# A vision-transformer block on one core: the up-projection as seven block products, attention ahead of it

## The chip, the cores and the metric

One core of one Trainium2 chip. The metric is the device time of one execution in microseconds; lower is better. All arrays are laid out on the host before the launch; the kernel itself is one program for TensorE (PE), VectorE (DVE), ScalarE (ACT), GpSimd (POOL) and SyncE (SP), which only issues transfers. Each engine has its own instruction queue and waits on semaphores. SBUF holds 128 partitions; matmuls write into eight PSUM banks of 128 x 512 float32.

## What is computed

1024 tokens (4 images of 256 patches of 64 pixels) of 512 channels:

```python
h = tok(blocks, x)                       # distance of each patch to 512 blocks
h = h + attn(layernorm(h))               # 16 heads of 32, relu(q), relu(k), linear attention, w_proj, bias
# feed-forward:
up_w, down_w = sign(up_weight), sign(down_weight)         # 2048 x 512 and 512 x 2048
hidden = relu(einsum('bsd,hd->bsh', layernorm(h), up_w) * up_scale)
out = einsum('bsh,dh->bsd', hidden, down_w) * down_scale * output_scale
h = h + out
```

Weights of the feed-forward are only signs. Scaling by the positive reciprocal deviation of the layer norm is moved behind the relu and the down-projection, so the up-projection reads the centred tokens alone.

## The kernel before

**Precision.** A float32 operand is cut into a high half (`_hi`, type fp32r, rounded on writing) and a low half (`_lo`, what is left of it); signs are exact in one. So each product with a sign matrix takes two matmuls per 128 channels, and one with two real operands takes three (`three`, L219).

**Front (to about 23 us of the profile).** Block distances (L785, L786), products of the block table with `w_qkv` (`centred`, L760: `M` 0 to 2, 8 matmuls each), and the layer norm's scales. Then units in an order written out by hand, one list for each engine (`pe_order` L155, `act_order` L158, `dve_order` L160, `pool_order` L162): `kq` i makes 512 columns of keys or queries; `G` and `VK` i the key-value product of image i; `out`, `aT`, `proj`, `x`, `xT` i the output, its transpose, the projection, the centred tokens and their transpose for tile i of 128 tokens. `held` (L178) names the units whose PSUM banks must have been read before a unit may write; `bank` (L164) gives the banks. On VectorE `xa` i (`features`, L612) makes three instructions from SBUF alone (product, cast, subtraction), `sqa` one product of `uft` with itself and a sum. On GpSimd `bias` adds to `h_sb` and `wp` (L362) splits the projection weight: `wp_hi`, then `wp_lo`, 2048 columns each, behind a wait for `xa_done` 2, since the buffers overlap.

**Feed-forward.** 1024 tokens are two chunks of 512. For a chunk there are 16 steps over hidden tiles of 128: `up` (L789) takes 8 matmuls of 512 columns (4 channel tiles, two halves of x) into bank 0 or 1; ScalarE's `relu` (L432) reads it into `hid`; VectorE casts it (`hid_hi`, L629) and subtracts (`hid_lo`, L631); `down` (L799) takes 8 matmuls (4 token tiles, two halves) that add into four banks. ScalarE makes the signs: `sign_up` (L425) and `sign_down` (L429), both anew for each chunk. `up` runs two steps ahead of `down`. Attention of tiles 4 to 7 stands between the first ten steps of chunk 0 (`side`, L186). The last four down steps of chunk 1 are taken tile by tile (`last_down`, L937), so that scaling and storing of a tile can start early.

**After a chunk.** VectorE scales the sums (`scale_sums`, L633), GpSimd (chunk 0, L379) or VectorE (chunk 1, L740) adds `h_sb`, SP stores.

**Transfers.** All in SP's queue: `w_qkv`, `w_proj`, then behind `m_done` 3 the up weights as four loads of 1 MB, behind `vk_done` 4 the down weights, at the end the outputs.

Of the kernel before, what the change touches and what calls it, by code (L numbers as in the profile page):

```python
# [16 lines left out]
ST = HID // P  # L17
CH = 4 * P
# [11 lines left out]
def vit_tower(nc, uf_t, uf_tok, blocks, blocks_t, w_qkv, w_proj, b_proj, w_up, w_down, up_scale, down_scale,  # L30
# [12 lines left out]
    with ExitStack() as ctx:  # L43
# [8 lines left out]
        def sem(name):  # L52
# [32 lines left out]
        t_copy = sb("t_copy", [P, 2, C])  # L85
# [20 lines left out]
        ld_up = [sem(f"ld_up{i}") for i in range(4)]  # L106
# [25 lines left out]
        t_done, th_done, tl_done = sem("t_done"), sem("th_done"), sem("tl_done")  # L132
        tc_done, tp_done = sem("tc_done"), sem("tp_done")
# [26 lines left out]
        dve_order = steps("scale1 low1 kq0 xa0 kq1 kq2 kq3 xa1 sqa0 VK0 kq8 kq9 VK1 kq10 kq11 out0 out1 aT0 out2 aT1 "  # L160
                          "proj0 VK2 out3 aT2 proj1 aT3 VK3 proj2 xT0 proj3 xT1 out4 xT2 xT3 out5 aT4")
        pool_order = steps("wp0 bias4 bias5 bias6 bias7")  # L162

        bank = {("kq", 4): (5,), ("kq", 5): (4,), ("kq", 6): (7,), ("kq", 7): (0,), ("G", 0): (1,), ("kq", 8): (2,),  # L164
# [3 lines left out]
                ("out", 2): (0, 1), ("aT", 1): (6,), ("kq", 15): (2,), ("proj", 0): (3,), ("out", 3): (1, 2),  # L168
# [21 lines left out]
        ffn = [("up", 0), ("up", 1)] + [(kind, s + (kind == "up") * 2) for s in range(10) for kind in ("down", "up")]  # L190
        for step, more in zip(ffn, side + [[("rs", 0)]]):
            for mine in (pe_order, act_order, dve_order, pool_order):
                mine += [step] + more

        def turn(mine, key):

            return [k for k in mine if k[0] in ("aT", "xT")].index(key)

        by_pool = [("xT", 4), ("xT", 5), ("xT", 6)]
        by_vector = [key for key in dve_order if key[0] in ("aT", "xT") and key not in by_pool]  # L200
        h_bank = [0, 1, 2, 7]

        def low_half(key):

            return (tp_done, by_pool.index(key) + 1) if key in by_pool else (tl_done, by_vector.index(key) + 1)

        def read_out(key):

            kind, i = key
            if kind in ("aT", "xT"):  # L210
                return (tc_done, by_pool.index(key) + 1) if key in by_pool else low_half(key)
            return {"kq": (kq_lo, k_tile(i) + 1) if is_k(i) else (kq_hi, i + 1), "M": (m_dup, 4) if i == 1 else (v_done, 1),
                    "G": (g_out, i + 1), "VK": (vk_full, i + 1), "out": (att_done, 2 * (i + 1)),
                    "proj": (h2_done, i + 1)}[kind]
# [777 lines left out]
```

## Time and profile before

| | before |
|---|---|
| median of 3 runs | 198.42 us (198.06 to 198.66) |
| the profiled execution | 198.32 us |
| its span, first to last instruction | 196.3 us |
| granted TensorE clock, mean | 0.995 |

Shares of the page that matter beside these: DMA moved 16.13 MB at a mean of 82 GB/s; GpSimd is busy to about 40 us and rarely after.

How to read it: a row of the timeline is an instruction with its start, its duration, its engine and line, the tiles that it writes and reads, and in brackets the idle time before it with its releaser. Matmuls overlap: a row of 0.39 us stands for 0.23 us of TensorE's time, the distance to the next start. On ScalarE and VectorE, too, the next start can lie a little before the end of a row. A chain piece is what the end of the program waited for.

### The profile page before, as it was taken

The numbers are of one execution on the slowest core, as the hardware profiler recorded it, in microseconds if no ns is written. First come the engines' busy times: TensorE is split into PE (matmuls) and PEld (weight loads), VectorE is DVE, ScalarE is ACT, GpSimd is POOL, SyncE is SP. The second block draws the span as 40 slices with busy tenths as digits, with TensorE's granted clock in tenths as the row PEclk, the third lists the DMA queues.
The fourth block names the chain that finished last, engine by engine and source line by source line (L and its number), as shares of the span: only waits on it lengthen the run. The fifth ranks groups of instructions, "written<-read, shape, count | busy, mean of one in ns | idle before, by whom it ended". The sixth has DMA issues, their size and how long they took to land.

```text
span 196.3 us, 2655 instructions
## 1 busy us (share of the span) xinstructions
PE 190.7 (97%) x904; PEld 154.7 (79%) x904; DVE 105.5 (54%) x227; ACT 94.8 (48%) x168; POOL 35.2 (18%) x49
## 2 busy tenths in 40 slices
PE   7999999999999999999999999999999999999991
PEld 7566578888899887888878888888888888888680
DVE  5897958367577354664462562334752422422674
ACT  4476765342567264464461753644634634535600
POOL 7487069700000002002003000002610000000000
PEclk9999999999999999999999999999999999999998
DMA  5995099300896000000000000000220000000013
GB/s 132 369 386 184 1 336 386 138 0 5 297 354 258 3 0 0 0 3 0 0 2 0 0 0 3 0 0 0 107 107 0 0 0 0 0 0 0 5 75 139
DMA packets 8954, 16.13 MB, mean 82 GB/s; under 512 B 1264, under 2 KB 1264, under 8 KB 8944
## 3 DMA queue, kind: packets, MB, share of 16 engines
q1 hardware_dynamic: 8864, 15.74, 22.2%
q10 hardware_dynamic: 80, 0.26, 0.5%
q8 instruction: 6, 0.10, 0.2%
q14 instruction: 4, 0.03, 0.1%
HBM read 13.90 MB, written 2.10 MB: 82 GB/s over the span
## 4 chain that ended last, share of the span: by engine, by line
PE 95%; DVE 1%; ACT 1%; issue 1%; POOL 0%; ACTq 0%; POOLq 0%
PE ps L794 28%; PE ps L809 26%; PE ps L897 11%; PE ps L768 5%; PE ps L867 4%; PE ps L885 4%; PE ps L941 3%; PE ps L843 3%; PE ps L853 2%; PE ps L747 2%; PE ps L829 1%; PE ps L785 1%; PE ps L830 1%; PE ps L836 1%; PE ps L786 1%; PE ps L835 1%
## 5 line engine op out<-in xcount | busy, mean ns | idle before, releaser
L794 PE MATMUL ps<-x2t_hi,up_sgn 128*128 128x512 f32 (+1 forms) x136 | 51.2, 381 | 0.0
L794 PE MATMUL ps<-x2t_lo,up_sgn 128*128 128x512 f32 (+1 forms) x136 | 50.7, 377 | 0.0
L434 ACT ACTIVATE hid<-ps,us 128x512 f32<-128x512 f32 x32 | 22.0, 688 | 57.1 <-PE ps L794 57.1
L629 DVE CAST hid_hi<-hid 128x512 fp32r<-128x512 f32 x30 | 13.6, 453 | 57.0 <-ACT hid L434 57.0
L809 PE MATMUL ps<-dn_sgn,hid_hi 128*128 128x512 f32 x112 | 44.0, 393 | 0.0
L809 PE MATMUL ps<-dn_sgn,hid_lo 128*128 128x512 f32 x112 | 43.6, 390 | 0.0
L794 PEld LDWEIGHTS ps<-x2t_hi,up_sgn 128*128 128x128 f32 x136 | 25.6, 188 | 4.6
L794 PEld LDWEIGHTS ps<-x2t_lo,up_sgn 128*128 128x128 f32 x136 | 25.6, 188 | 4.5
L809 PEld LDWEIGHTS ps<-dn_sgn,hid_lo 128*128 128x128 f32 x112 | 21.0, 188 | 4.3
L809 PEld LDWEIGHTS ps<-dn_sgn,hid_hi 128*128 128x128 f32 x112 | 21.0, 188 | 4.3
L631 DVE TENSOR_TENSOR hid_lo<-hid,hid_hi 128x512 fp32r<-128x512 f32 x30 | 21.7, 725 | 1.0
L427 ACT ACTIVATE up_sgn<-up_raw 128x512 fp32r<-128x512 f32 (+1 forms) x32 | 19.9, 624 | 0.0
L430 ACT ACTIVATE dn_sgn<-dn_raw 128x512 fp32r<-128x512 f32 (+1 forms) x30 | 18.7, 623 | 0.0
L371 POOL TENSOR_TENSOR x2t_lo<-t_copy,x2t_hi 128x512 fp32r<-128x512 f32 x3 | 3.9, 1290 | 61.9 <-ACT t_copy L473 61.9
L897 PE MATMUL ps<-wp_hi,at_hi 128*128 128x512 f32 x32 | 13.0, 407 | 0.0
L897 PE MATMUL ps<-wp_lo,at_hi 128*128 128x512 f32 x32 | 12.5, 391 | 0.0
L897 PE MATMUL ps<-wp_hi,at_lo 128*128 128x512 f32 x32 | 12.5, 391 | 0.0
L696 DVE SCALAR_TENSOR_TENSOR h_sb<-ps,sqa,h_sb 128x512 f32<-128x512 f32 x8 | 6.0, 751 | 10.6 <-PE ps L897 10.6
L379 POOL TENSOR_TENSOR h_sb<-scaled,h_sb 128x512 f32<-128x512 f32 x4 | 5.3, 1340 | 33.2 <-DVE scaled L642 33.2
L768 PE MATMUL ps<-w_sb,bc 128*128 128x512 f32 x24 | 11.2, 595 | 0.0
L353 POOL TENSOR_TENSOR h_sb<-h_sb,bp_b 128x512 f32<-128x512 f32 x8 | 10.0, 1283 | 0.1
L467 ACT ACTIVATE at_hi<-ps 128x512 fp32r<-128x512 f32 x8 | 4.8, 596 | 10.6 <-PE ps L885 10.6
(141 smaller groups left out, 262.4 us busy)
## 6 DMA issues: line engine op xcount, KB each, us to landing
up_raw<-w_up SPq DMA_DIRECT2D x4, 1024.0 KB, 10.2
w_sb<-w_qkv SPq DMA_DIRECT2D x6, 512.0 KB, 7.5
dn_raw<-w_down SPq DMA_DIRECT2D x2, 1024.0 KB, 7.1
out<-h_sb SPq DMA_DIRECT2D x8, 256.0 KB, 2.0
dn_raw<-w_down SPq DMA_DIRECT2D x1, 1536.0 KB, 12.2
wp_raw<-w_proj SPq DMA_DIRECT2D x1, 1024.0 KB, 11.6
dn_raw<-w_down SPq DMA_DIRECT2D x1, 512.0 KB, 3.3
uf_raw<-uf_t ACTq DMA_DIRECT2D x1, 256.0 KB, 4.8
```

The lines of the kernel that those rows point to most:

```text
L353: nc.gpsimd.tensor_tensor(h_sb[:, t, :], h_sb[:, t, :], bp_b[:], ALU.add).then_inc(h_bias, 1)
L427: nc.scalar.activation(up_sgn[:, step % 2], up_raw[:, :, bass.ds(c * P, P)], ACT.Sign).then_inc(upsgn_done, 1)
L430: nc.scalar.activation(dn_sgn[:, step % 2], dn_raw[:, c, :], ACT.Sign).then_inc(dnsgn_done, 1)
L434: nc.scalar.activation(hid[:, step % 2, :], ps[:, step % 2, :], ACT.Relu, scale=us[:, bass.ds(c, 1)]).then_inc(relu_done, 1)
L629: nc.vector.tensor_copy(hi, hid[:, slot, :]).then_inc(hidh_done, 1)
L631: nc.vector.tensor_tensor(lo, hid[:, slot, :], hi.bitcast(f32), ALU.subtract).then_inc(hidl_done, 1)
L768: last = mm(ps[:, 4 + i, :], bc[:, t, :], w_sb[:, t, col:col + C], start=(t == 0), stop=(t == CT - 1))
L794: last = mm(ps[:, step % 2, tokens], up_sgn[:, step % 2, t, :], x2t[chunk][part][:, t, tokens], start=(part == 0 and t == 0), stop=(part = ...
L809: last = mm(ps[:, acc_bank[chunk][i], :], half[:, step % 2, i * P:(i + 1) * P], dn_sgn[:, step % 2, :], start=(begin and part == 0), stop= ...
L867: last = mm(o[:, g // 2, g % 2, :], qs[i // TPC][:, g, (i % TPC) * P:(i % TPC + 1) * P], vk[:, b_i % 2, g, :], start=True, stop=True)
L885: last = nc.tensor.transpose(ps[:, bank[kind, i][0], g_cols[g]], src[:, g_cols[g]], ident[:])
L897: last = mm(one_bank((kind, i)), ats[a][:, i % 2, g, :], wps[b][:, g, :], start=(g == 0 and j == 0), stop=(g == CT - 1 and j == 2))
```

## The change

Hidden tiles are taken in pairs (`NP` = 8). For a pair the product has four blocks of 256 channels and 512 tokens: weights A (even tile) and B (odd tile), each with two channel halves, against the two channel halves of the first and second chunk of tokens. The eight block products are replaced by seven (Winograd's form of Strassen's scheme): `pa`, `pb`, `pc`, `pd`, `pe`, `pf`, `pg`, each of 4 matmuls of 512 columns.

- On the weights' side GpSimd makes four sums of signs per pair (`S`: S1 to S4, 256 columns each) from `sga` and `sgb`, the signs that ScalarE makes once per pair instead of once per chunk.
- On the tokens' side, for tiles 4 to 7, T1 to T4 are sums and differences of the two chunks' transposed tokens, which are kept in float32 (`x32`, copied by ScalarE, `xc`). VectorE makes T3 and T2 (`ta`, `tc`), GpSimd T1 and T4 (`tb`, `td`); ScalarE rounds them (`ho`, `he`, `bh`), GpSimd and VectorE subtract (`lo`; `le`, `bl`). The low halves of chunk 0 (`xT`) go to GpSimd.
- `pa`, `pf`, `pe`, `pc` add into one bank one after another; ScalarE reads it between them into `s1`, `s2`, `s4` and last as the result. `pb`, `pg`, `pd` are read by VectorE, which adds `s1`, `s4`, `s2`. Results of chunk 1 are kept in SBUF over the up weights that are no longer needed (`kept`).
- High halves of hidden tiles are made by ScalarE (`ha`, `hb`: relu), low halves by VectorE (maximum with 0, then subtraction).
- All attention comes first; then the pairs, each with two down steps of chunk 0 (`da`, `db`); then the 16 down steps of chunk 1 (`last`), with signs made anew.
- `wp` waits for `m_done` 3 and `u1_lo` 2 instead of `xa_done` 2. Up weights come as eight loads of 0.5 MB, half of them behind `proj_done` and `xt_done` 8; the first two loads of down weights wait for `g_done` 4.

```diff
+        for p in range(NP):
+            if p > 0:
+                pe_order += ([("pf", p), ("pg", p), ("pe", p), ("db", p - 1), ("pc", p)] + [("da", p + 1)] * (p + 1 < NP)
+                             + [("pd", p)])
...
+            if p + 2 < NP:
+                pe_order += [("pa", p + 2), ("pb", p + 2)]
...
                 elif kind == "wp":
                     pool.wait_ge(ld_wp, 16)
-                    pool.wait_ge(xa_done, 2)
+                    pool.wait_ge(m_done, 3)
+                    pool.wait_ge(u1_lo, 2)
...
+            def product(bank, weights, y_hi, y_lo, start=False):
+
+                for k in range(2):
+                    for part, y in enumerate((y_hi, y_lo)):
+                        last = mm(ps[:, bank, :], weights(k), y[:, k, :], start=(start and k == 0 and part == 0),
+                                  stop=(k == 1 and part == 1), skip_group_check=True)
+                return last
...
+                elif kind == "pf":
+                    pe.wait_ge(s1_done, i + 1)
+                    pe.wait_ge(s_done, 4 * i + 4)
+                    if i == 0:
+                        pe.wait_ge(le_done, TPC)
...
+                elif kind == "pe":
+                    pe.wait_ge(s2_done, i + 1)
+                    product(a_bank[i % 2], lambda k: combos[i % 2][:, S1, k, :], z_hi[:, T1], z_lo[:, T1]).then_inc(pe_done, 1)
```

The new orders from the last projections on:

```
PE    ... proj5 xT4 aT7 proj6 xT5 proj7 xT6 pa0 pb0 xT7 pa1 pb1 da0 pf0 pg0 pe0 da1 pc0 pd0
ACT   ... xc5 x6 bh5 ho5 he5 xc6 x7 pa0 xc7 ho6 ha0 he6 pa1 he7 ho7 bh6 ha1 pf0 da1 bh7 pe0
DVE   ... proj6 ta5 tc5 le4 proj7 le5 ta6 tc6 pb0 ta7 tc7 ha0 le6 le7 pb1 bl4 bl5 bl6 ha1 bl7 pg0
POOL  wp0 S0 bias4 bias5 bias6 bias7 xT2 xT1 xT0 xT3 tb4 td4 lo4 tb5 td5 lo5 tb6 td6 tb7 td7 lo6 lo7
```

At the front VectorE's order is `scale1 low1 kq0 kq1 xa0 kq2 kq3 sqa0 xa1 VK0`, TensorE's `M2 kq4 kq5 kq6 G0 kq7 G1 kq8 VK0 kq9 VK1 kq10 out0`. In `last` k from 4 on, ScalarE's sign waits for `es_used` k - 3, raised when `last` k - 4 has left.

## Rows read from the trace of the kernel before

**Rows 1.** Page, part 1: busy us, share of the span and instructions by engine

```profile
PE 190.7 (97%) x904; PEld 154.7 (79%) x904; DVE 105.5 (54%) x227; ACT 94.8 (48%) x168; POOL 35.2 (18%) x49
```

**Rows 2.** Chain that ended last, three of its pieces: start us, us, what

```profile
28.98 0.90 PE ps L853 x8
...
153.35 1.81 PE ps L794 x8
...
155.17 1.81 PE ps L809 x8
```

**Rows 3.** Timeline, steady loop: start us, us, engine, line, instruction

```profile
122.14 0.39 PE L794 MATMUL ps<-x2t_lo,up_sgn 128*128 128x512 f32 x1
...
122.56 0.69 ACT L434 ACTIVATE hid<-ps,us 128x512 f32<-128x512 f32 x1 [1.90 <-PE ps L794]
...
123.15 0.62 ACT L427 ACTIVATE up_sgn<-up_raw 128x512 fp32r<-128x512 f32 x1
...
123.67 0.62 ACT L430 ACTIVATE dn_sgn<-dn_raw 128x512 fp32r<-128x512 f32 x1
```

**Rows 4.** Timeline, end: a matmul that waits for VectorE, its neighbours

```profile
184.53 0.69 DVE L631 TENSOR_TENSOR x2t_lo<-hid,x2t_hi 128x512 fp32r<-128x512 f32 x1
...
184.75 0.39 PE L941 MATMUL ps<-dn_sgn,hid_lo 128*128 128x512 f32 x1
...
185.37 0.47 PE L941 MATMUL ps<-x2t_hi 128*128 128x512 f32 x1 [0.23 <-DVE x2t_lo L631]
...
185.68 0.39 PE L941 MATMUL ps<-x2t_hi,x2t_lo 128*128 128x512 f32 x1
...
186.64 0.47 PE L941 MATMUL ps<-x2t_hi 128*128 128x512 f32 x1
```

**Rows 5.** Timeline, VectorE (DVE) and GpSimd (POOL), 134 to 144 us

```profile
134.24 0.43 DVE L629 CAST hid_hi<-hid 128x512 fp32r<-128x512 f32 x1 [2.54 <-ACT hid L434]
...
134.70 0.69 DVE L631 TENSOR_TENSOR hid_lo<-hid,hid_hi 128x512 fp32r<-128x512 f32 x1
...
136.14 2.54 POOL L379 TENSOR_TENSOR h_sb<-scaled,h_sb 128x512 f32<-128x512 f32 x2 [31.44 <-DVE scaled L642]
...
137.86 1.10 DVE L629 CAST hid_hi<-hid 128x512 fp32r<-128x512 f32 x1 [1.15 <-ACT hid L434]
...
140.43 2.73 POOL L379 TENSOR_TENSOR h_sb<-scaled,h_sb 128x512 f32<-128x512 f32 x2 [1.75 <-DVE scaled L642]
...
142.04 1.67 DVE L631 TENSOR_TENSOR hid_lo<-hid,hid_hi 128x512 fp32r<-128x512 f32 x1
```

**Rows 6.** Timeline, front, 19 to 30 us: PE, VectorE, GpSimd

```profile
19.84 3.59 PE L768 MATMUL ps<-w_sb,bc 128*128 128x512 f32 x8
...
24.83 0.42 DVE L616 TENSOR_TENSOR xa<-uft,rr 128x256 f32<-128x256 f32 x1
...
25.68 0.57 DVE L619 TENSOR_TENSOR xa_lo<-xa,xa_hi 128x392 fp32r<-128x392 f32 x1
...
26.17 0.68 DVE L651 SCALAR_TENSOR_TENSOR sq_junk<-uft 128x512 f32<-128x512 f32 x1
...
26.41 2.22 POOL L365 TENSOR_SCALAR wp_hi<-wp_raw 128x2048 fp32r<-128x2048 f32 x1 [7.82 <-DVE xa_lo L619]
...
28.71 4.59 POOL L367 TENSOR_TENSOR wp_lo<-wp_raw,wp_hi 128x2048 fp32r<-128x2048 f32 x1
...
29.92 0.71 DVE L666 TENSOR_TENSOR vk<-ps,mask 128x528 f32<-128x528 f32 x1 [2.34 <-PE ps L853]
```

**Rows 7.** Groups by line and shape: count, busy us, mean ns, idle before

```profile
L467 ACT ACTIVATE at_hi<-ps 128x512 fp32r<-128x512 f32 x8 | 4.8, 596 | 10.6 <-PE ps L885 10.6
...
L490 ACT ACTIVATE x<-h_sb,nm 128x512 f32<-128x512 f32 x8 | 5.7, 717 | 3.8 <-DVE nm L699 3.8
...
L696 DVE SCALAR_TENSOR_TENSOR h_sb<-ps,sqa,h_sb 128x512 f32<-128x512 f32 x8 | 6.0, 751 | 10.6 <-PE ps L897 10.6
...
L371 POOL TENSOR_TENSOR x2t_lo<-t_copy,x2t_hi 128x512 fp32r<-128x512 f32 x3 | 3.9, 1290 | 61.9 <-ACT t_copy L473 61.9
```

More of the change, by code:

```diff
@@ L17 @@
 ST = HID // P
+NP = ST // 2
 CH = 4 * P
@@ L160, in vit_tower @@
[L160 to L164, printed above, removed]
[3 rows of a table removed]
-                ("out", 2): (0, 1), ("aT", 1): (6,), ("kq", 15): (2,), ("proj", 0): (3,), ("out", 3): (1, 2),
[3 rows of a table removed]
+        pe_order = steps("kq0 kq1 kq2 kq3 M2 kq4 kq5 kq6 G0 kq7 G1 kq8 VK0 kq9 VK1 kq10 out0 kq11 G2 kq12 aT0 out1 G3 "
+                         "kq13 out2 aT1 out3 VK2 kq14 proj0 aT2 kq15 proj1 out4 VK3 proj2 aT3 xT0 aT4 out5 xT1 out6 "
+                         "proj3 aT5 xT2 out7 proj4 xT3 aT6 proj5 xT4 aT7 proj6 xT5 proj7 xT6 pa0 pb0 xT7 pa1 pb1 da0 "
+                         "pf0 pg0 pe0 da1 pc0 pd0")
@@ new lines, in vit_tower @@
+        act_order = steps("kq0 high1 kq1 dup1 kq2 kq3 kq4 kq5 M2 G0 kq6 kq7 G1 kq8 kq9 kq10 kq11 G2 kq12 aT0 G3 aT1 "
+                          "kq13 sa0 kq14 aT2 kq15 sb0 x0 da0 sa1 x1 aT3 aT4 xT0 x2 xc0 xT1 xc1 aT5 x3 xT2 xc2 aT6 xT3 "
+                          "x4 xc3 xc4 bh4 aT7 x5 ho4 he4 xc5 x6 bh5 ho5 he5 xc6 x7 pa0 xc7 ho6 ha0 he6 pa1 he7 ho7 bh6 "
+                          "ha1 pf0 da1 bh7 pe0")
+        dve_order = steps("scale1 low1 kq0 kq1 xa0 kq2 kq3 sqa0 xa1 VK0 kq8 kq9 out0 kq10 kq11 VK1 out1 aT0 aT1 VK2 "
+                          "out2 proj0 out3 aT2 proj1 out4 VK3 proj2 aT3 out5 out6 aT4 proj3 aT5 proj4 out7 aT6 proj5 "
+                          "ta4 tc4 aT7 proj6 ta5 tc5 le4 proj7 le5 ta6 tc6 pb0 ta7 tc7 ha0 le6 le7 pb1 bl4 bl5 bl6 ha1 "
+                          "bl7 pg0")
@@ new lines, in vit_tower @@
+        pool_order = steps("wp0 S0 bias4 bias5 bias6 bias7 xT2 xT1 xT0 xT3 tb4 td4 lo4 tb5 td5 lo5 tb6 td6 tb7 td7 lo6 "
+                           "lo7")
+        bank = {("kq", 4): (5,), ("kq", 5): (1,), ("kq", 6): (7,), ("G", 0): (4,), ("kq", 7): (3,), ("G", 1): (5,),
[4 rows of a table added]
+                ("kq", 15): (7,), ("proj", 1): (5,), ("out", 4): (0, 1), ("VK", 3): (2, 3), ("proj", 2): (6,),
+                ("aT", 3): (1,), ("xT", 0): (4,), ("aT", 4): (0,), ("out", 5): (2, 3), ("xT", 1): (7,),
+                ("out", 6): (5, 6), ("proj", 3): (1,), ("aT", 5): (6,), ("xT", 2): (4,), ("out", 7): (2, 3),
+                ("proj", 4): (7,), ("xT", 3): (4,), ("aT", 6): (0,), ("proj", 5): (6,), ("xT", 4): (5,),
+                ("aT", 7): (7,), ("proj", 6): (3,), ("xT", 5): (4,), ("proj", 7): (0,), ("xT", 6): (2,),
+                ("xT", 7): (0,)}
@@ L190, in vit_tower @@
[L190 to L200, printed above, removed]
+        held = {"kq4": "M1", "kq5": "kq1", "kq7": "kq3", "G1": "kq4", "kq8": "M2", "VK0": "kq5 kq2", "kq9": "kq0",
[9 rows of a table added]
@@ L201, in vit_tower @@
+        pool_order += [("ds", 0)]
+        pe_order += [("last", 0), ("last", 1), ("db", NP - 1)] + [("last", k) for k in range(2, ST - 4)]
+        act_order += [("last", k) for k in range(2, ST)]
+        for k in range(2, ST):
+            dve_order += [("last", k)] + [("sum", k - 4)] * (4 <= k < 8)
         h_bank = [0, 1, 2, 7]
-        def low_half(key):
-            return (tp_done, by_pool.index(key) + 1) if key in by_pool else (tl_done, by_vector.index(key) + 1)
         def read_out(key):
@@ new lines, in last_down @@
+            def last_down(i, n):
+                hi, lo, signs = last_set(ST - 4 + n)
+                for part, half in enumerate((hi, lo)):
+                    done = mm(ps[:, acc_bank[1][i], :], half[:, i * P:(i + 1) * P], signs, start=False,
+                              stop=(n == 3 and part == 1))
+                if n == 3:
+                    done.then_inc(acc_done, 1)
+            for n in range(3):
+                pe.wait_ge(es_sign, ST - 3 + n)
+                pe.wait_ge(es_low, ST - 3 + n)
+                last_down(0, n)
```

673 lines of the change are left out of this document (394 added, 279 removed), and 25 rows, old and new, of tables (bank, held).

## The prediction

> **What bounds the kernel now.** I read the busy line first: TensorE is busy 190.7 us of 196.3, every other engine at most 54% [rows 1]. A busy matmul row says little by itself, since matmuls overlap, so the second view is the chain that ended last. In its steady part it is nothing but TensorE: eight 512-column matmuls take 1.81 us, up-projection and down-projection in turn, with no wait between [rows 2]. That is 0.2266 us a matmul, and it is the price of everything below. The third view is the timeline: where an engine hands over, how much later does the next one start? The last up matmul starts at 122.14 and ScalarE's relu at 122.56, so a reader of PSUM starts 0.42 us after the last matmul's start. That relu takes 0.69, and ScalarE's next instructions follow after 0.59 and 0.52 us [rows 3]. When TensorE really waits it starts 0.15 us after the releaser's end (184.53 + 0.69 = 185.22 to 185.37), and the next matmul follows after 0.31 instead of 0.23: a wait costs its length plus 0.08 [rows 4]. The kernel is bound by TensorE's count of matmuls, so a change gains what it removes there, less what it opens as gaps.
>
> **What the change removes.** Each pair of hidden tiles now takes seven products of 4 matmuls (two channel tiles, high and low half) for both token halves; before it was 2 tiles x 2 token halves x 8 = 32. Over 8 pairs 256 matmuls become 224. The down-projection keeps its 256, attention its own. 32 x 0.2266 = **-7.25 us**. At the end, the last pairs of up-projections no longer feed the last down steps: four matmuls from 185.37 to 186.64 take 1.27 instead of 0.91, and the one before starts 0.39 late (0.62 after its forerunner, not 0.23) [rows 4], 0.75 in sum. But the new step `last 15` may start its sign only when `last 11` has left (`es_used`), 8 matmuls = 1.81 us before it is wanted, and its chain is 0.19 (0.42 less one matmul) + 0.52 + 0.60 + 0.69 + 0.15 = 2.15, plus 0.08: 0.4 comes back. Net **-0.35**.
>
> **What it adds, the steady pairs.** TensorE needs 44 x 0.2266 = 9.97 us a pair. ScalarE has ten instructions of 0.52 to 0.59 spacing, some 5.5 us; VectorE five of about 0.75, 3.8 us; GpSimd's four sign sums of 256 columns, priced below at 0.74 each, 3 us, and they are made a pair ahead (some 7 us of slack). All of it lies beside TensorE. One chain does not: `pf`, `pg`, `pe` run in this order, and `pe` adds onto the bank that ScalarE must first read (`s2`). With `pf` starting at 0, its last matmul starts at 0.68, ScalarE 1.10, ends 1.79, TensorE may start 1.94; it arrives after two products, 1.81. So 0.13 + 0.08 = 0.21 us a pair, x7 = **+1.5** (the first pair is in the handover below). Nearest rows give 0 as the lower end (ScalarE releasing faster than VectorE did in rows 4) and 0.6 a pair as the upper one (ScalarE caught in a 0.52 instruction). The other bank readouts have a down step of 1.81 between: free. Behind the waiting `pe` stand `db`, `pc`, `da`, nothing else is late. The second half's 16 down steps need 1.22 of ScalarE and 0.69 of VectorE per 1.81: free.
>
> **GpSimd and VectorE exclude each other.** This is the row I chose to rest the rest on. Undisturbed, the cast takes 0.43 and the subtraction of two SBUF tensors 0.69. While GpSimd adds (136.14 to 138.68) a cast begun at 137.86 takes 1.10 and ends 0.28 after GpSimd; while it adds from 140.43 to 143.16 a subtraction begun at 142.04 takes 1.67 and ends 0.55 after it; and GpSimd's pair took 2.73 instead of 2.54, it had waited for the cast between [rows 5]. A VectorE instruction that also reads PSUM is not touched: `vk` at 29.92 takes 0.71 under a 4.59 us GpSimd subtraction [rows 6]. So blocked work ends 0.14 less than its own duration after the blocker. The Trainium skill (GPSIMD Engine Reference, section Key points) says that GpSimd shares its SBUF interfaces with VectorE and contends with instructions in a 2-port perf mode or with two SBUF inputs. It gives no price; the trace agrees on which forms suffer and adds that they wait until GpSimd is through.
>
> **At the front.** GpSimd's split of the projection weight waits now for the last of `xa_lo` and idles 7.82 us for it; it runs from 26.41 (2.22) and 28.71 (4.59) when VectorE has nothing of the blocked kind left [rows 6]. The change lets it start with `m_done` 3, at about 23.1 (the third product of `M` ends at 22.9 to 23.0 by the row at 19.84 [rows 6]). Now it meets VectorE. VectorE, by its new order: low half of k 1 done, `xa` 0 to 23.7 (GpSimd behind it, to 25.8), k 2, k 3 to 24.8, `sq_junk` (0.68) blocked to 26.3, a sum to 27.1; GpSimd's 4.59 us starts its reading after `sq_junk` and ends at 30.8; `xa` 1 (0.42, a cast, 0.57) is blocked and ends 32.1, `vk` 32.8. TensorE, counted on from 22.87 in its new order (four kq at 0.46, two G at 1.39, two VK at 0.90 less overlap [rows 2], two more kq, three restarts) wants `vk` at 30.9. **+2.1 us.** Lower end 0 (the form of GpSimd's reads does not block), upper 3.0 (GpSimd gets in before `xa_lo` 0 and G 0 waits too).
>
> **At the handover to the feed-forward.** Before, tiles 4 to 7 of attention stood between down steps. Now all attention is first, and the seven products need the differences of both halves: for tiles 4 to 7 GpSimd does `tb`, `td` (256 columns) and `lo` (512), VectorE `ta`, `tc` (256) and `le` (512). Prices: GpSimd 1.29 for 512 [rows 7], from it and 4.59 for 2048 [rows 6] 0.74 for 256; VectorE 0.42 and 0.69; ScalarE's copies 0.60, `x` 0.72, `h_sb` 0.75 [rows 7] and 0.19 after. These exclude each other. I walked the orders from the end of `proj7` (0), three queues side by side. Up to there TensorE is covered (per tile of 4.4 us on TensorE VectorE has some 3 to 4.9, ScalarE 2.5 to 4). `x7` ends 2.29, so `xT7` starts 2.44, not 2.28. `lo5` holds GpSimd to 1.85: `le5` 2.40, `tb6` 3.00, `ta6` 3.28, `tc6` 3.73, `td6` 4.51, `ta7` 4.79, `tb7` 5.39, `tc7` 5.67, low half of `ha0` 6.28, `td7` 6.88, `le6` 7.43, `lo6` 8.58, `le7` 9.13, `lo7` 10.28. TensorE reaches `da0` at 4.73 and gets `ha0` at 6.43 (1.7 late); `pf0` follows at 8.33 and gets `le7` at 9.28 (0.95); `pg0` at 10.27 gets `lo7` at 10.43. With four restarts and `xT7` and `pa2` (0.15 each) **+3.4 us**. Without exclusion the same walk gives 1.1; with GpSimd's and VectorE's work fully in a row and ScalarE's answers between, 7.5. I take the walk. Behind `lo7` on GpSimd stands the sign sum of pair 1, 3 us, done before `pf1` asks for it.
>
> The queues moved past: SP loads half the up weights after `xt_done` 8 and needs them two pairs (20 us) later; the first down rows now wait for G 3 instead of VK 3, earlier. Both cost nothing; if a load came 20 us late each microsecond more would count.
>
> **Sum.** 196.3 - 7.25 - 0.35 + 1.5 + 2.1 + 3.4 = 195.7 span; the profiled execution lasted 198.32 against its span of 196.3, so 2.0 are outside: 197.7. The median of the runs lies 0.1 above that execution, inside my rounding. I forecast 197.7: nearly all of the gain given back.
>
> **Rivals.** (a) The exclusion is shorter or the orders dodge it: front 0, handover 1.1. 196.3 - 7.25 - 0.35 + 1.5 + 1.1 + 2.0 = **193.3**. For: GpSimd idles most of the time, and `vk` was untouched. Against: rows 5. (b) On the other side, the handover: GpSimd's twelve instructions, each after an answer of ScalarE, take one interface in turn with VectorE, and `lo7` ends at 14.3 instead of 10.3. 197.7 + 4 = **201.7**. It is slower than before from `lo7` at 11.2 on. For: one blocked instruction moves all behind it on three queues. (c) ScalarE is not free when `pf` ends: 0.8 a pair instead of 0.21, 7 x 0.6 = 4.2, **201.9**. Against: 5.5 us of work in 9.97. (d) That the products were not seven is out: the loop issues 28 matmuls a pair.
>
> **How the numbers follow.** A measurement of this kernel tells about 0.3% from no change (0.6 us). Forecast 0.47 (own range 196 to 199.5), (a) 0.27 (192.5 to 196), (b) 0.20, (c) 0.06. Faster than 197.8 holds 0.20 of the forecast's case and all of (a): 0.47; within 0.3% 0.18; slower 0.09 + 0.26 = 0.35. Leaving a tenth out at each end gives 193.8 to 201.5.
>
> **What would show it.** Right: 224 full up matmuls where 240 full and 32 half ones stood; `xa` 1 on VectorE lengthened under a 4 us GpSimd row near 27 to 31 and TensorE idle some 2 us before `out`; gaps before `da0`, `pf0`, `pg0`, released by VectorE and GpSimd; a gap of about 0.2 before each `pe`. Wrong: no long VectorE rows beside GpSimd (then a), or TensorE gaps inside the steady pairs of more than 0.3, or a clock below full after the gaps.

## The result

| | before | changed |
|---|---|---|
| median | 198.54 us (4 runs, 198.06 to 198.84) | 196.21 us (4 runs, 195.84 to 196.57) |
| ratio, 95% interval | | 0.9885 (0.9856 to 0.9914) |
| the profiled execution, its span | 198.32 us, 196.3 us | 196.39 us, 194.6 us |
| granted clock, mean | 0.995 | 1.0 |

On another chip, beside the first experiments, the changed kernel took 196.32 us (five runs) at a ratio of 0.9898 (0.9883 to 0.9913). The change makes the kernel 1.1% faster. The forecast of 197.7 us was 1.5 us too high; the direction and the range held, but narrowly: 0.7 us of saving were forecast and 2.3 came, and 196.21 lies 0.2 above the lower end of the forecast's own range (196 to 199.5).

The page after, parts 1 and 4: busy us, share and instructions of each engine; then the chain that ended last, by engine.

```profile
PE 185.8 (95%) x856; PEld 147.2 (76%) x856; DVE 125.0 (64%) x230; ACT 111.4 (57%) x197; POOL 76.4 (39%) x94
...
PE 79%; DVE 13%; ACT 4%; POOL 1%; issue 1%; ACTq 0%; POOLq 0%
```

Against [rows 1] TensorE has 48 instructions fewer (240 full and 32 half up matmuls became 224 full ones) and is busy 4.9 us less; the span is only 1.7 us shorter. GpSimd's work has doubled, from 35.2 to 76.4 us. The 3.2 us between these two differences is new idle time of TensorE, most of it at two places, the front and the handover. The gaps sum to more than that: a row lasts 0.39 us where the next start is due after 0.23, so 0.16 us of every gap still count as busy. The gaps are therefore read below from start to start, in four stretches.

**The front**, 23 to 34 us of the changed kernel: start, duration, engine, line, instruction, and in brackets the idle time before it.

```profile
23.86 1.93 POOL L428 TENSOR_SCALAR wp_hi<-wp_raw 128x2048 fp32r<-128x2048 f32 x1 [5.32 <-issue]
...
25.09 1.23 DVE L783 SCALAR_TENSOR_TENSOR sq_junk<-uft 128x512 f32<-128x512 f32 x1
...
25.88 4.91 POOL L430 TENSOR_TENSOR wp_lo<-wp_raw,wp_hi 128x2048 fp32r<-128x2048 f32 x1
...
26.97 4.10 DVE L759 TENSOR_TENSOR xa<-uft,rr 128x256 f32<-128x256 f32 x1
...
31.12 0.39 PE L986 MATMUL ps<-mb,u 128*128 128x512 f32 x1
...
31.99 0.70 DVE L798 TENSOR_TENSOR vk<-ps,mask 128x528 f32<-128x528 f32 x1
...
32.79 1.14 PE L1020 MATMUL ps<-vk,q 128*128 128x132 f32 x8 [1.28 <-DVE vk L798]
```

This is [rows 6] with GpSimd's split moved ahead. A product that took 0.42 us takes 4.10 and ends at 31.07, 0.28 after GpSimd's subtraction; `sq_junk`, 0.68 before, takes 1.23 and ends 0.53 after `wp_hi`. GpSimd waits as well: its subtraction takes 4.91 instead of 4.59, because `sq_junk` ends only at 26.32. Behind the product stand the cast, the subtraction and `vk`, and TensorE starts `out` 1.67 us after the row at 31.12 where 0.23 is the pace.

**The handover**, 79 to 85 us of the changed kernel, same columns.

```profile
79.53 0.50 PE L956 MATMUL ps<-b_hi,sga_odd 128*128 128x512 f32 x1 [0.33 <-DVE hid L849]
...
80.87 1.11 POOL L447 TENSOR_TENSOR z_raw<-x,z_raw 128x256 f32<-128x256 f32 x1 [0.36 <-DVE z_raw L831]
...
81.32 1.21 DVE L839 TENSOR_TENSOR z_lo<-z_raw,z_hi 128x512 fp32r<-128x512 f32 x1
...
81.54 0.47 PE L966 MATMUL ps<-dn_sgn,hid_hi 128*128 128x512 f32 x1 [0.82 <-DVE hid_lo L865]
...
81.94 3.43 POOL L451 TENSOR_TENSOR z_lo<-z_raw,z_hi 128x512 fp32r<-128x512 f32 x2
...
82.74 1.50 DVE L839 TENSOR_TENSOR z_lo<-z_raw,z_hi 128x512 fp32r<-128x512 f32 x1 [0.21 <-ACT z_hi L595]
...
84.38 0.47 PE L956 MATMUL ps<-z_hi,s_even 128*128 128x512 f32 x1 [0.78 <-DVE z_lo L839]
```

VectorE's subtraction, 0.69 alone, takes 1.21 behind `td7` and 1.50 behind `lo6`; GpSimd's last two, 2 x 1.29 alone, take 3.43. TensorE waits for the results before `pb1` (79.53), `da0` (81.54) and `pf0` (84.38).

**A steady pair**, 94 to 106 us of the changed kernel: the read of `pf`'s bank and what TensorE does with it; the last row is the same step a pair later.

```profile
94.26 0.69 ACT L647 ACTIVATE s<-ps,us 128x512 f32<-128x512 f32 x1 [0.63 <-PE ps L956]
...
94.74 0.39 PE L956 MATMUL ps<-z_lo,s_odd 128*128 128x512 f32 x1
...
95.00 0.50 PE L956 MATMUL ps<-z_hi,s_odd 128*128 128x512 f32 x1
...
95.34 0.39 PE L956 MATMUL ps<-z_lo,s_odd 128*128 128x512 f32 x1
...
105.15 0.50 PE L956 MATMUL ps<-z_hi,s_even 128*128 128x512 f32 x1
```

`pe` begins 0.26 us after its forerunner and its second matmul 0.34 after it, where both would be 0.23; the rest of the loss lies in the two matmuls behind them. A pair takes 105.15 - 95.00 = 10.15 us, 0.18 above 44 x 0.2266 = 9.97. The fourth stretch is the tail, with one late matmul (0.41 late, and 0.08 more before its successor).

### The profile page after: what moved, and what is told of

Read it like the earlier page. It is cut to its first block, busy times and chain, and to the rows that moved or that the text cites. A ratio compares the mean times of both kernels' runs of the same rounds, so it can differ in the third digit from the quotient of the medians.

```text
span 194.6 us, 2579 instructions
## 1 busy us (share of the span) xinstructions
PE 185.8 (95%) x856; PEld 147.2 (76%) x856; DVE 125.0 (64%) x230; ACT 111.4 (57%) x197; POOL 76.4 (39%) x94
## 4 chain that ended last, share of the span: by engine, by line
PE 79%; DVE 13%; ACT 4%; POOL 1%; issue 1%; ACTq 0%; POOLq 0%
PE ps L956 25%; PE ps L966 25%; PE ps L1041 10%; PE ps L1020 4%; PE ps L1033 3%; PE ps L1104 3%; DVE xa L759 2%; PE ps L931 2%; PE ps L910 2%; PE ps L999 1%; DVE z_lo L839 1%; ACT h_sb L517 1%; DVE st L733 1%; DVE k_lo L790 1%; POOL z_raw L447 1%
## 5 line engine op out<-in xcount | busy, mean ns | idle before, releaser
L966 PE MATMUL ps<-dn_sgn,hid_hi 128*128 128x512 f32 x64 | 25.0, 391 | 0.8 <-DVE hid_lo L865 0.8
L966 PE MATMUL ps<-dn_sgn,hid_lo 128*128 128x512 f32 x64 | 24.9, 390 | 0.0
L874 DVE SCALAR_TENSOR_TENSOR b_lo<-up_raw,b_hi 128x512 fp32r<-128x512 f32 x16 | 13.0, 813 | 10.3 <-ACT b_hi L535 10.2
L856 DVE SCALAR_TENSOR_TENSOR hid<-ps,us,s 128x512 f32<-128x512 f32 x8 | 6.0, 752 | 16.8 <-PE ps L956 16.8
L465 POOL TENSOR_TENSOR s_even<-sgb_even 128x256 fp32r<-128x256 f32 x4 | 3.0, 742 | 30.9 <-ACT sgb_even L612 30.7
L966 PEld LDWEIGHTS ps<-dn_sgn,hid_hi 128*128 128x128 f32 x64 | 12.0, 188 | 3.8 <-issue 1.2
L966 PEld LDWEIGHTS ps<-dn_sgn,hid_lo 128*128 128x128 f32 x64 | 12.0, 188 | 2.5
L956 PE MATMUL ps<-z_hi,s_even 128*128 128x512 f32 x32 | 13.0, 406 | 0.8 <-DVE z_lo L839 0.8
L956 PE MATMUL ps<-z_hi,s_odd 128*128 128x512 f32 x32 | 13.0, 407 | 0.0
L956 PE MATMUL ps<-z_lo,s_odd 128*128 128x512 f32 x32 | 12.5, 391 | 0.0
L956 PE MATMUL ps<-z_lo,s_even 128*128 128x512 f32 x32 | 12.5, 390 | 0.0
L657 ACT ACTIVATE up_raw<-ps,us 128x512 f32<-128x512 f32 x8 | 5.5, 690 | 11.2 <-PE ps L956 11.2
L849 DVE SCALAR_TENSOR_TENSOR hid<-ps,us,s 128x512 f32<-128x512 f32 x8 | 6.0, 749 | 6.6 <-PE ps L956 6.6
## 6 DMA issues: line engine op xcount, KB each, us to landing
wp_raw<-w_proj SPq DMA_DIRECT2D x1, 1024.0 KB, 11.2
```

What stands on the lines that cost most here:

```text
L465: nc.gpsimd.tensor_tensor(c[:, S1], b[:, 0:2], b[:, 2:4], ALU.add).then_inc(s_done, 1)
L849: nc.vector.scalar_tensor_tensor(hid[:, 0, :], ps[:, b_bank, :], us[:, 2 * i:2 * i + 1], s1[:], op0=ALU.mult, op1=ALU.add).then_inc(c11_do ...
L856: nc.vector.scalar_tensor_tensor(hid[:, 1, :], ps[:, c_bank, :], us[:, 2 * i + 1:2 * i + 2], s2[:], op0=ALU.mult, op1=ALU.add).then_inc(c2 ...
L874: nc.vector.scalar_tensor_tensor(lo, kept(i), 0.0, hi.bitcast(f32), op0=ALU.max, op1=ALU.subtract).then_inc(es_low, 1)
L956: last = mm(ps[:, bank, :], weights(k), y[:, k, :], start=(start and k == 0 and part == 0), stop=(k == 1 and part == 1), skip_group_check= ...
L966: last = mm(ps[:, banks[n], :], half[:, n * P:(n + 1) * P], signs, start=(start and part == 0), stop=(done is not None and part == 1))
```

## The experiments

Every ratio is to the kernel before, run on the same chip beside the experiment: its medians were 198.47 (with e1 to e3), 198.74 (e4 to e7) and 198.31 us (e8 to e10). The changed kernel to compare with has 196.32 us, ratio 0.9898, span 194.5. My theory is that of the prediction: fewer matmuls give the gain, and GpSimd and VectorE in each other's way take most of it back. The rival is that something else makes the gaps (ScalarE's answers, the plain length of the queues), or that the 32 matmuls are worth another amount.

**e1: is it the overlap at the front?** The split waits again until VectorE's work is done, as before.

```diff
                     pool.wait_ge(m_done, 3)
                     pool.wait_ge(u1_lo, 2)
+                    pool.wait_ge(xa_done, 2)
                     nc.gpsimd.tensor_scalar(wp_hi...
```

> The changed kernel, but GpSimd's split of the projection weight waits again for xa_done 2, as before the change. My theory (GpSimd's long subtraction holds an SBUF interface that VectorE's product xa needs): the product of xa 1 goes from 4.10 us back to 0.42, TensorE's 1.4 us gap before the first out closes, 1.4 to 1.5 us less, about 194.8. Rival (VectorE's new order is simply too long before vk, and the 4.10 us row is a wait that only moves): the gap stays over 1 us, 196 us or, if the projection weight now comes too late for proj 0, more.

Measured: 194.70 us, ratio 0.9807 (0.9793 to 0.9821), 1.6 us below the changed kernel. Timeline of e1, front:

```profile
26.64 0.42 DVE L760 TENSOR_TENSOR xa<-uft,rr 128x256 f32<-128x256 f32 x1
...
28.24 1.90 POOL L429 TENSOR_SCALAR wp_hi<-wp_raw 128x2048 fp32r<-128x2048 f32 x1 [9.32 <-DVE xa_lo L763]
...
29.95 0.71 DVE L799 TENSOR_TENSOR vk<-ps,mask 128x528 f32<-128x528 f32 x1 [1.90 <-PE ps L1010]
...
30.23 4.59 POOL L431 TENSOR_TENSOR wp_lo<-wp_raw,wp_hi 128x2048 fp32r<-128x2048 f32 x1
...
31.58 1.06 PE L1021 MATMUL ps<-vk,q 128*128 128x132 f32 x8
```

The product is back at 0.42; `vk` is ready at 30.66, and `out` starts with no wait. The split is 4.0 us later (30.23 + 4.59 = 34.82 instead of 30.79) and nobody misses it: its first reader, `proj0`, starts at 42.9 us in the changed kernel. The earlier start bought nothing and cost all of the front's gap.

**e10: overlap, or the reading?** At the front GpSimd stays where the change put it, but writes zeros instead of subtracting.

```diff
-                    nc.gpsimd.tensor_tensor(wp_lo[:], wp_raw[:], wp_hi[:].bitcast(f32), ALU.subtract).then_inc(wpl_done, 1)
+                    nc.gpsimd.memset(wp_lo[:].bitcast(f32), 0.0).then_inc(z_set, 1)
+                    pool.wait_ge(z_set, 1)
+                    nc.gpsimd.memset(wp_lo[:].bitcast(f32), 0.0).then_inc(z_set, 1)
+                    pool.wait_ge(z_set, 2)
+                    nc.gpsimd.memset(wp_lo[:, 0, :].bitcast(f32), 0.0).then_inc(wpl_done, 1)
```

> The changed kernel, but GpSimd's low half of the projection weight (4.59 us, two SBUF inputs) is three memsets of about the same length in sum, begun at the same time, which read nothing; so that low half is left out (zeros). My theory (what counts is the reading): xa 1 on VectorE takes 0.42 us, not 4.10, TensorE's 1.4 us gap before the first out closes, 1.3 to 1.5 us less than the changed kernel. Rival (any long GpSimd instruction beside it does that, or a wait behind it): the gap stays.

Measured: 194.70 us, ratio 0.9820 (0.9805 to 0.9836). Timeline of e10, front:

```profile
25.66 1.81 POOL L431 MEMSET wp_lo<- 128x2048 f32 x1
...
26.77 0.42 DVE L764 TENSOR_TENSOR xa<-uft,rr 128x256 f32<-128x256 f32 x1
...
27.22 0.47 DVE L766 CAST xa_hi<-xa 128x392 fp32r<-128x392 f32 x1
...
27.53 1.91 POOL L433 MEMSET wp_lo<- 128x2048 f32 x1
...
29.53 0.71 DVE L803 TENSOR_TENSOR vk<-ps,mask 128x528 f32<-128x528 f32 x1 [1.24 <-PE ps L1014]
```

The time is that of e1, and `out` again starts with no wait. VectorE's product runs at full pace inside a GpSimd instruction of 2048 columns. What stops such an instruction is not that GpSimd is busy, it is that GpSimd reads SBUF. The Trainium skill says this in SBUF — State Buffer, section "SBUF: two separate sides": the shared ports are an exclusive lock held for a whole instruction, and a VectorE instruction with two SBUF inputs meets it only against a GpSimd instruction that reads SBUF. The rows agree on each part (4.10 us beside a subtraction, 0.42 beside a memset). The prediction used the coarser line of another page and read the lock off the trace.

The cast at 27.22, which has one SBUF input, seems to behave otherwise. It takes 0.47 us where e1 has 0.36, and ends at 27.69, 0.22 after the first memset (25.66 + 1.81 = 27.47). That is again 0.14 less than its own duration after the blocker: by this one row a cast waits for a GpSimd instruction that only writes, too.

**e2: the handover without `lo`.** GpSimd's four subtractions of 512 columns, `lo4` to `lo7`, become memsets, so the low halves of T1 and T3 are left out. The memsets for one tile take 1.54 us in sum (71.44 to 72.98), no less than the 1.29 of the subtraction, so GpSimd's queue does not become shorter by them.

```diff
-                    nc.gpsimd.tensor_tensor(z_lo[:, T1:T3 + 1, :, tokens(i)]..., ALU.subtract)
+                    nc.gpsimd.memset(both, 0.0)                        # and three more: once whole, twice a part
```

> The changed kernel, but GpSimd's four low halves lo4 to lo7 (1.29 us each, two SBUF inputs) are memsets of about the same length in sum, which read nothing; so the low halves of T1 and T3 are left out (zeros). Same queue, same waits, same signals. My theory (exclusion by what is read): VectorE's le5, le6, le7 are no longer lengthened, TensorE's stalls at da0 and pf0 shrink by 1.0 to 1.5 us together, about 195.0. Rival (the stalls come from the chain of waits through GpSimd's queue alone, whatever it does): the same stalls, 196.2 within 0.3.

Measured: 195.17 us, ratio 0.9844 (0.9826 to 0.9863), 1.15 us below. Timeline of e2, handover:

```profile
80.64 1.21 DVE L845 TENSOR_TENSOR z_lo<-z_raw,z_hi 128x512 fp32r<-128x512 f32 x1
...
81.25 0.52 POOL L454 MEMSET z_lo<- 128x512 f32 x1
...
81.83 0.53 POOL L456 MEMSET z_lo<- 128x512 f32 x1
...
82.06 0.69 DVE L845 TENSOR_TENSOR z_lo<-z_raw,z_hi 128x512 fp32r<-128x512 f32 x1 [0.21 <-ACT z_hi L601]
```

The subtraction beside a memset takes 0.69 where it took 1.50; the one behind `td7`, which still reads, keeps its 1.21. The waits before `pb1` (0.60) and most of that before `pf0` (0.93 to 0.12) are gone, the 0.98 before `da0` stays, against what I expected, and before `pg0` the 0.22 grow to 0.56: there TensorE waits for GpSimd's last memset.

**e7: GpSimd reads nothing at all there.** As e2, and `tb`, `td` of tiles 4 to 7 are memsets too.

```diff
-                    nc.gpsimd.tensor_tensor(z_raw[:, T1, :, tokens(i)], channels(i, 0), channels(i - TPC, 0), ALU.subtract)
+                    nc.gpsimd.memset(z_raw[:, T1, :, tokens(i)], 0.0)  # twice, then a part; T4 alike
```

> As e2_lo_as_memset, and tb and td are memsets of about their length too; so T1 and T4 are left out (zeros) beside the low halves of T1 and T3. No GpSimd instruction of the handover reads SBUF. My theory: VectorE's ta, tc, le show 0.42 and 0.69 us throughout, and what is left of TensorE's stalls (0.25 at xT7, some 0.5 at da0) is dependence alone; 0.4 to 0.8 us less than e2, about 194.6. Rival (what e2 left is dependence alone): 195.2 as e2.

Measured: 194.28 us, ratio 0.9777 (0.9759 to 0.9795), span 192.6. Timeline of e7, handover:

```profile
80.31 0.68 DVE L853 TENSOR_TENSOR z_lo<-z_raw,z_hi 128x512 fp32r<-128x512 f32 x1
...
80.38 0.53 POOL L462 MEMSET z_lo<- 128x512 f32 x1
...
80.54 0.47 PE L980 MATMUL ps<-dn_sgn,hid_hi 128*128 128x512 f32 x1 [0.70 <-DVE hid_lo L879]
```

All blocked rows are gone and with them 194.5 - 192.6 = 1.9 us. What stays is one gap of 0.86 before `da0` and some tenths behind it: the chain from `pb0` over ScalarE and VectorE to `ha0` is late even when nobody is blocked. So of the handover's 3.3 us, 1.9 are the exclusion and 1.4 the order itself. Both differ from my expectation: e7 is 0.9 below e2 and not 0.4 to 0.8, and what is left before `da0` is 0.86 and not 0.5.

**e3: the steady gap.** `pf` of the next pair is taken between `pa` and `pb` of the pair before, so that ScalarE has a product more to read the bank.

```diff
-                pe_order += [("pa", p + 2), ("pb", p + 2)]
+                pe_order += [("pa", p + 2), ("pf", p + 1), ("pb", p + 2)]
...
-            act_order += [("hb", p)]
+            act_order += [("hb", p)] + [("pf", p + 1)] * (p + 1 < NP)
...
-            dve_order += [("pd", p)] + [("pb", p + 2)] * (p + 2 < NP) + [("hb", p)]
+            dve_order += [("pd", p), ("hb", p)] + [("pb", p + 2)] * (p + 2 < NP)
```

> The changed kernel, but in the pairs 1 to 6 the product pf is issued one place earlier, ahead of pb of the pair after next, so that two products instead of one lie between pf and pe (with the readouts in the same order on ScalarE and VectorE). My theory (pe waits for ScalarE's readout of pf, 0.14 a pair): the small gap before pe goes in pairs 2 to 6, 0.7 us less, about 195.5. Rival (the 0.14 is TensorE's own restart at a new accumulation and follows the order): the gap moves to another product, 196.2. A third way: hb is late for db and a new gap of 0.2 or more a pair takes its place.

Measured: 195.43 us, ratio 0.9844 (0.9828 to 0.9860), 0.9 us below. Timeline of e3, where `pe` of pair 2 begins:

```profile
104.81 0.39 PE L958 MATMUL ps<-z_lo,s_even 128*128 128x512 f32 x1
...
105.04 0.39 PE L958 MATMUL ps<-z_hi,s_even 128*128 128x512 f32 x1
...
105.26 0.39 PE L958 MATMUL ps<-z_lo,s_even 128*128 128x512 f32 x1
```

The step is 0.23 on both sides. Pair 7, which has no `pa` two ahead, keeps its gaps. All six pairs from 1 to 6 lose the gap (the first gets a restart of 0.06 before `pf1` for it): 6 x 0.18 is 1.1, of which 0.9 came.

**e4: what are 32 matmuls worth?** Each `pb` is computed twice, the second time over the first: 8 x 4 = 32 full matmuls more.

```diff
+                    product(b_bank, lambda k: sga[i % 2][:, 2 + k, :], b_hi[:, 1], b_lo[:, 1], start=True)
                     product(b_bank, lambda k: sga[i % 2][:, 2 + k, :], b_hi[:, 1], b_lo[:, 1],
                             start=True).then_inc(pb_done, 1)
```

> The changed kernel with each pb product issued twice (the second starts the bank anew, so the result is the same): 8 x 4 = 32 more matmuls, as many as the change took away. My theory (the steady pairs are bound by TensorE at 0.2266 us a matmul): 7.25 us more, some of it hidden where pb lies beside the handover's stalls: 6.0 to 7.3 more, 202.3 to 203.5. Rival (ScalarE or GpSimd paces the pairs): well under 5 us more.

Measured: 201.86 us, ratio 1.0159 (1.0137 to 1.0180); span 200.2, 5.7 above the changed kernel. Timeline of e4 before `da0`:

```profile
81.37 0.39 PE L956 MATMUL ps<-b_lo,sga_odd 128*128 128x512 f32 x1
...
81.75 0.47 PE L966 MATMUL ps<-dn_sgn,hid_hi 128*128 128x512 f32 x1
```

The wait before `da0` is 0.15 instead of 0.98 (81.75 - 81.37 - 0.23), and those before `xT7` and `pb1` are gone: 0.24 + 0.60 + 0.83 = 1.7 us of the added matmuls fell into gaps that were there. 5.7 + 1.7 = 7.4, close to 7.25. The price per matmul holds where TensorE is fed; the bare difference of 5.7 would have misled. The median, 5.5 us above that of the changed kernel, misses my expectation of 6.0 to 7.3 more, since more fell into gaps than I had counted. (The two kernels were measured on different chips.)

**e5: move the blocked work instead.** `tb`, `td` and `lo` of tiles 6 and 7 go from GpSimd to VectorE; one engine does not block itself.

```diff
-   DVE  ... le5 ta6 tc6 pb0 ta7 tc7 ha0 le6 le7 pb1 bl4 bl5 bl6 ha1 bl7 pg0
+   DVE  ... le5 ta6 tb6 tc6 td6 pb0 ta7 tb7 ha0 tc7 td7 le6 le7 lo6 lo7 pb1 bl4 ha1 bl5 bl6 bl7 pg0
-   POOL ... tb5 td5 lo5 tb6 td6 tb7 td7 lo6 lo7
+   POOL ... tb5 td5 lo5
```

> The changed kernel, but tb, td and lo of tiles 6 and 7 are VectorE's instead of GpSimd's (same operations; 0.42 and 0.69 us there against 0.74 and 1.29). My theory (the two engines exclude each other, so what counts is the sum of both, and VectorE is the shorter): 0.8 to 1.3 us less, about 195.2. Rival (they work side by side, so GpSimd's help is real): VectorE gets 2.8 us more in the 8 us before pf0 and pf0 comes 1 to 2 us later, 197 or more.

Measured: 196.61 us, ratio 0.9901 (0.9880 to 0.9921). That is no gain, and the expectation missed. Timeline of e5:

```profile
84.30 0.74 DVE L865 SCALAR_TENSOR_TENSOR hid<-ps,us,s 128x512 f32<-128x512 f32 x1
...
84.53 0.47 PE L972 MATMUL ps<-z_hi,s_even 128*128 128x512 f32 x1 [0.23 <-DVE z_lo L841]
...
85.08 0.63 ACT L664 ACTIVATE hid_hi<-hid 128x512 fp32r<-128x512 f32 x1 [2.00 <-DVE hid L865]
...
85.62 0.67 ACT L646 ACTIVATE s<-ps,us 128x512 f32<-128x512 f32 x1
...
86.34 0.50 PE L972 MATMUL ps<-z_hi,s_even 128*128 128x512 f32 x1 [0.65 <-ACT s L646]
```

The gaps that it aimed at did shrink: 0.98 to 0.46 before `da0`, 0.93 to 0.33 before `pf0`, 1.1 in sum. But `pf0` comes earlier now (83.13 instead of 84.38), and VectorE reads `pb1` no earlier (84.30; 84.16 in the changed kernel). ScalarE stands 2.00 us in front of `ha1`, which needs it, while behind `ha1` in its queue waits the read of `pf0`'s bank. `pe0` needs that read and is 0.80 late; 0.26 more before `pg0` (0.40 in all) and 0.15 more before `pb1` take the rest. The exclusion was replaced by a queue in the wrong order.

**e6 and e9: do the repairs add up?** e9 is e1 and e3 together, e6 is e1, e3 and e5.

> e1 and e3 together, without e5: 1.6 + 0.9 us less if they add, about 193.8 to 194.0; the difference to e6 is what e5 is worth beside them, which I now expect to be 0.2 us or less.

> The changed kernel with e1, e3 and e5 together. If the three stalls are separate places on TensorE, their gains add: 1.6 + 0.9 + about 1.0 less, about 192.8, 2.8% under the kernel before. If they hide one another, 194 or more.

Measured: e9 193.70 us, ratio 0.9784 (0.9748 to 0.9820); e6 194.22 us, ratio 0.9769 (0.9750 to 0.9789). e1 and e3 alone saved 1.62 and 0.89; 196.32 - 2.51 = 193.81, so front and steady pairs are independent. e5 on top adds nothing that the intervals can tell, as alone: the 0.82 before `pe0` is there in e6 as well. So e9 came as expected, and e6, expected at 192.8, missed by 1.4 us.

**e8: the queue in the right order.** As e6, with the two swaps that e5's timeline asks for.

```diff
-   ACT  ... ha1 pf0 da1 bh7 pe0
+   ACT  ... pf0 ha1 da1 bh7 pe0
-   DVE  ... lo7 pb1 bl4 ha1 bl5 bl6 bl7 pg0
+   DVE  ... lo7 pb1 ha1 bl4 bl5 bl6 bl7 pg0
```

> e6_three_mended with two places exchanged: on ScalarE the readout pf0 stands ahead of ha1 (which waits for VectorE's pb1), on VectorE ha1 ahead of bl4. My theory (e5 saved 1.1 us before pf0 and gave it back at pe0, because ScalarE stood at ha1 while pf0's bank was ready): the 0.8 us stall before pe0 goes, 193.4. Rival (VectorE's work is simply the bound of the handover): the stall moves to da1, 194.2.

Measured: 192.99 us, ratio 0.9733 (0.9721 to 0.9746). Timeline of e8:

```profile
82.00 0.47 PE L975 MATMUL ps<-z_hi,s_even 128*128 128x512 f32 x1 [0.17 <-DVE z_lo L858]
...
83.21 0.69 ACT L649 ACTIVATE s<-ps,us 128x512 f32<-128x512 f32 x1 [1.24 <-PE ps L975]
...
83.40 0.47 PE L975 MATMUL ps<-z_hi,s_even 128*128 128x512 f32 x1 [0.23 <-DVE z_lo L844]
...
83.95 0.63 ACT L667 ACTIVATE hid_hi<-hid 128x512 fp32r<-128x512 f32 x1
```

ScalarE reads `pf0`'s bank as soon as it is full (83.21) and turns to `ha1` after it, and the wait before `pe0` is gone; 0.16 before `da1` is what comes up in its place. Against e6 that is 0.7 us by the ratios (0.9769 to 0.9733, two chips), about the 0.8 expected. This is the best version: 2.7% under the kernel before and 1.7% under the changed one (0.9733 / 0.9898), with the same arithmetic.

## Why the prediction came out as it did

Step by step, predicted against what the profile after shows (us; negative is a gain):

| step | predicted | measured |
|---|---|---|
| 32 matmuls fewer | -7.25 | -7.25 (e4: 7.4 for 32) |
| tail | -0.35 | -0.34 |
| steady pairs | +1.5 | +1.6 |
| front | +2.1 | +1.5 |
| later start of the profiled execution | 0 | +0.3 |
| handover | +3.4 | +3.3 |
| not in the sum | 0 | -0.7 |
| span from 196.3 | 195.7 | 194.7 by these rows, 194.6 in the trace |

For the tail, the old gaps were 0.39 and 0.27 with 0.08 behind each, 0.83 in sum, and the new one is 0.49; the prediction's 0.75 had left out the last 0.08.

**Right: the matmuls and the exclusion.** The rule read from two pairs of rows [rows 5], that blocked work ends 0.14 less than its own duration after the blocker, gave the front row by row: `sq_junk` to 26.3 (26.32), the GpSimd subtraction to 30.8 (30.79), the product ending 0.28 after it (31.07), `vk` to 32.8 (32.69). The durations are the rule's merit; that the clock times agree to a tenth is in part luck, since `xa_lo` 0 ended 0.28 later than I had walked (23.98) and `wp_hi` took 1.93, not the 2.1 that I allowed. **Rival (a)**, no exclusion, would need `xa` and the subtractions at their bare 0.42 and 0.69; it falls by their 4.10 and 1.50. e1, e10, e2 and e7 each take the exclusion away in another manner, and the time follows: 1.6 us at the front, 1.9 at the handover. **Rival (b)** needed `lo7` to end 11.2 us or more after `proj7`; it ends 10.2 after it (85.37 against 75.13), by the walk 10.3. **Rival (c)**, ScalarE caught by other work, falls by the steady gap of 0.18 a pair.

**The front, 0.6 too dear.** The gap before `out` is 1.67 - 0.23 = 1.44, its restart 0.08, together 1.5; e1 and e10, which close it, are each 1.6 us faster. I had `vk` 1.9 us after TensorE wanted it (32.8 against 30.9); it came 1.34 after (32.69 against 31.35), and TensorE started 0.10 and not 0.15 behind it. The mis-sized terms are small ones on both sides. The other 0.28 is most likely no cost of the change: the row that [rows 6] has at 19.84 is at 20.12 here, but at 20.08 in the changed kernel's second profile, at 19.85 in e5 and at 20.97 in e9, and none of these kernels differs from the changed one before that row. The first matmul with `w_sb` starts between 7.34 and 8.49 us in the thirteen profiles, and the rest follows it, so the 0.28 lies inside what single executions differ by. There is only one profile of the kernel before, so more is not shown.

**The handover: right in sum, wrong in place.** I had 1.7 before `da0` and 0.95 before `pf0`. The trace has 0.60 before `pb1` and 1.06 before `da0`, 1.66 together, and 1.01 before `pf0`, each with its restart; the rest is 0.24, 0.22 and 0.19 before `xT7`, `pg0` and `pa2`. The 1.7 came in two pieces because `pb1` writes the bank that VectorE must first have read for `pb0`, and that read (78.73 in the trace) stands behind the blocked `le5` (76.44, 1.04 us) and `ta6` (77.41, 0.94 us). The walk had not followed this bank. The sum did not suffer since both waits hang on the same queue, but whoever had wanted to mend `da0` alone would have found the wait one step earlier.

**The steady pairs: right in sum by two errors.** I took 0.15 us from ScalarE's end to TensorE's start, and 0.08 for the restart, from a row in which TensorE waits for a result that it reads from SBUF [rows 4]. `pe` waits for something else, for its PSUM bank to be read, and there the start comes sooner and the restart costs more: 94.26 + 0.69 = 94.95, matmul at 95.00, the next one 0.11 late. It is not the engine that makes the difference. VectorE, after reading a bank, releases as fast, as the first two rows below show (152.47 + 0.75 = 153.22 to 153.28), and ScalarE's `x` for `xT7`, read from SBUF, takes 0.15 (77.50 to 77.65). The kernel before had such a row, the last two below (75.06 to 75.11):

```profile
152.47 0.75 DVE L856 SCALAR_TENSOR_TENSOR hid<-ps,us,s 128x512 f32<-128x512 f32 x1 [0.49 <-PE ps L956]
...
153.28 0.50 PE L956 MATMUL ps<-z_hi,s_odd 128*128 128x512 f32 x1
```

```profile
74.46 0.60 ACT L473 ACTIVATE t_copy<-ps 128x512 f32<-128x512 f32 x1
...
75.11 0.50 PE L897 MATMUL ps<-wp_hi,at_hi 128*128 128x512 f32 x1
```

So the wait is 0.04 and not 0.13, the restart 0.14 and not 0.08, and each of six pairs costs 0.18, not 0.21, 1.1 us in sum. Against this, pair 7 costs 0.5 where I had 0.2. There is no `pa` and `pb` two ahead any more, so between `pd6` and `pg7`, which share a bank, stands one product only: `pg7` is 0.10 late, and before `pe7` the wait is 0.21 (ScalarE's read of `pf7` ends at 154.46), each with a restart of 0.11.

**What I left out: small losses of the kernel before.** The old first chunk had two gaps of 0.14 before projections, each with a restart of 0.11, and its 32 half matmuls took 0.119 each, 3.81 where sixteen full ones take 3.63. Rows from the timeline of before, the last of them 0.37 ahead of the projection's row at 75.11:

```profile
60.05 0.28 PE L794 MATMUL ps<-x2t_hi,up_sgn 128*128 128x256 f32 x1
...
60.17 0.28 PE L794 MATMUL ps<-x2t_lo,up_sgn 128*128 128x256 f32 x1
...
74.74 0.39 PE L809 MATMUL ps<-dn_sgn,hid_lo 128*128 128x512 f32 x1
```

0.50 + 0.18 = 0.7 us went away with the old order. This is the step that I missed: I priced the new order's gaps to a tenth and took the old one for free of any. It is also the largest of the errors. With the 0.6 of the front, and against the 0.3 of the later start, it makes 1.0 of the 1.1 us between the predicted span and the real one. The other 0.4 of the 1.5 us lies outside the span: I added the 2.0 of the execution before, the profiled one after has 196.39 - 194.6 = 1.8, and its execution was 0.2 above the median. Some 0.1 us of the span stays unassigned.

## What to carry to other kernels

Work moved to an idle GpSimd is not free: while it reads SBUF, a VectorE instruction with two SBUF inputs that came second waited here for its end each time, so start long GpSimd passes when VectorE only reads PSUM, or when their result is really due. When a saving on the bound engine comes back smaller than counted, list the bound engine's gaps in both kernels, with the old one's too, and ask of each whose queue holds the releaser; a queue with the right work in the wrong order (e5 against e8) costs as much as the blocked engine. When you price matmuls by adding some, first subtract what falls into gaps that are already there.

## What the runs showed of the hardware

- For a VectorE instruction with two SBUF inputs the exclusion depends on what the GpSimd instruction reads: beside a subtraction of 2048 columns a VectorE product took 4.10 us, beside a memset of 2048 columns 0.42. A GpSimd instruction with one SBUF input blocks as well (`sq_junk` 1.23 instead of 0.68 beside `wp_hi`). It works both ways: GpSimd's subtractions took 4.91 for 4.59, and 3.43 for 2.58. A cast with one SBUF input waited as well: 1.10 instead of 0.43 beside an addition [rows 5], and, in one row, 0.47 instead of 0.36 beside e10's memset.
- How soon TensorE starts after the releaser's end depends on what it waited for. After a PSUM bank was read it was 0.05 to 0.06 us, with ScalarE (94.95 to 95.00; in e5 86.29 to 86.34) as with VectorE (153.22 to 153.28), and the next matmul came 0.11 late. After a result that it reads from SBUF it was 0.14 to 0.15, with VectorE (82.74 + 1.50 = 84.24 to 84.38), ScalarE (77.50 to 77.65) and GpSimd's memset (84.24 to 84.39 in e2), and the next 512-column matmul came 0.08 late. Before `out` it was 0.10.
